# New instruction lists for all engines of a one-core attention and feed-forward block, with three small rewrites

### Which function is being tuned?

```python
xn = layernorm(x)                                   # no weights
q, k, v = split(xn @ W_qkv + b_qkv)                 # W_qkv: 128 x 384
scores = (q @ k.T) / sqrt(128 * 32) * band(32)      # j in (i-32, i]
att = layernorm(scores @ v) * ln_w + ln_b
w = clip(round(W / s), -8, 7) * s                   # s = max|W| / 7
out = x + att + (xn @ w + bias + (xn @ a) @ b)
```

### What does the change do?

The lists of all four engines are written anew: which engine normalises which tile, and in what order each does its work. The waits that the helpers computed now stand in PE's list. For the first four tiles VectorE makes mean * rstd - 1 for each tile in one instruction and normalises with a subtraction, where a shift was made by two instructions for a pair of tiles. VectorE, no longer ScalarE, takes k out of PSUM. The power, its eps and its wait for the last unit are split into two halves. PE has one more filler matmul at the start, and the matmul for the bias column is 128 columns wide in place of 3.

```diff
-        BY_ACT = (1, 0, 2, 5, 12, 19, 22, 20, 25, 26, 28)
-        BY_DVE = (3, 7, 8, 9, 16, 27, 24, 30, 29, 31)
-        BY_POOL = (4, 6, 10, 11, 15, 13, 14, 18, 17, 21, 23)
+        BY_ACT = (4, 11, 15, 14, 23, 20, 27)
+        BY_DVE = (1, 0, 3, 2, 6, 8, 18, 19, 24, 26, 30, 29, 31)
+        BY_POOL = (5, 7, 10, 9, 12, 13, 17, 16, 22, 21, 28, 25)
...
+            def last_second_norm(n):
+                first = (UNITS - 1) * TILES + n * HALF
+                own = slice(first, first + HALF)
+                pool.wait_ge(last_vareps2_ready, n + 1)
+                nc.gpsimd.tensor_tensor(rstd2[:, own], vareps2[:, own], minus_half[:, 0:HALF],
+                                        ALU.pow).then_inc(last_rstd2_ready, 1)
...
-            second_norm(6)
-            add_x(5)
-            last_second_norm()
+            add_x(5)
+            second_norm(6)
+            last_second_norm(0)
+            last_second_norm(1)
             add_x(6)
             add_x(7, 0, 1)
             add_x(7, 1, 1)
...
+            def evacuate_k():
+                dve.wait_ge(qkvT_done, 1)
+                dve.wait_ge(bias_ready, 1)
+                nc.vector.tensor_scalar(qkvT[:, C:2 * C], o_ps[1][:, 0:C], float(C), bias_col[:, 1:2], ALU.mult,
+                                        ALU.add).then_inc(kT_ready, 1)
...
+            def negate_shift(t):
+                dve.wait_ge(rstd_ready, group_of(t) + 1)
+                nc.vector.scalar_tensor_tensor(negated[:, t:t + 1], meanvar[:, t, 0:1], rstd[:, t:t + 1], ones[:, 0:1],
+                                               ALU.mult, ALU.subtract).then_inc(negated_ready, 1)
...
             aggregate(1)
-            first_minus(0)
+            negate_shift(1)
+            negate_shift(0)
             add_eps(1)
-            first_plus(0)
+            normalise(1)
+            normalise(0)
             moments(4)
             moments(5)
             moments(6)
             aggregate(2)
-            first_minus(1)
             moments(7)
             add_eps(2)
-            first_plus(1)
+            evacuate_k()
+            negate_shift(3)
             aggregate(3)
+            negate_shift(2)
+            normalise(3)
+            add_eps(3)
+            normalise(2)
...
+            normalise(18)
...
+            aggregate(7)
+            normalise(19)
+            add_eps(7)
...
             mask_scores(1, 1, 0, 0, 3 * REACH)
             mask_scores(1, 2, 1, 0, 3 * REACH)
-            aggregate(7)
-            add_eps(7)
...
             pe.wait_ge(ones_set, 1)
-            keep_busy(3, o_ps[0])
+            keep_busy(4, o_ps[0])
...
-            nc.tensor.matmul(y_ps[:, 0:3], bqkv_rows[:, :], ident[0:3, 0:3], start=True, stop=True).then_inc(bias_done, 1)
+            nc.tensor.matmul(y_ps[:, 0:C], bqkv_rows[:, :], ident[0:3, :], start=True, stop=True).then_inc(bias_done, 1)
...
             attention_out(1, o_ps[1])
+            scores(1)
             transpose_unit(4)
-            scores(1)
-            project_z(4)
-            mix_tokens(2, sx_ps)
+            pe.wait_ge(sxT_ready, 2)
+            mix_tokens(2, sx_ps)
+            pe.wait_ge(vT_ready, 1)
+            form_wf()
+            project_z(4)
```

More of the change, by code:

```diff
@@ L96, in band_block_kernel @@
         shift = sb("shift", [C, NT])
+        negated = sb("negated", [C, NT])
         xt = sb("xt", [C, NT, C])
@@ L127, in band_block_kernel @@
         pool_chain = sem("pool_chain")
+        constants_set = sem("constants_set")
         s_ps_zeroed = sem("s_ps_zeroed")
@@ L153, in band_block_kernel @@
         first_chain = sem("first_chain")
+        negated_ready = sem("negated_ready")
         shift_dve = sem("shift_dve")
@@ L168, in band_block_kernel @@
         ssq_ready = sem("ssq_ready")
-        vareps2_ready = sem("vareps2_ready")
+        last_vareps2_ready = sem("last_vareps2_ready")
         rstd2_chain = sem("rstd2_chain")
         rstd2_ready = sem("rstd2_ready")
+        last_rstd2_ready = sem("last_rstd2_ready")
         att_ready = sem("att_ready")
@@ L202, in wait_shift @@
             if g < SHIFT_BY_DVE:
-                engine.wait_ge(shift_dve, g + 1)
+                engine.wait_ge(shift_dve, g + 1 - OWN_SHIFT)
             else:
@@ L245, in _ @@
             nc.gpsimd.memset(eps_col[:, :], EPS)
-            nc.gpsimd.memset(inv_rows[:, :], 1.0 / C)
+            nc.gpsimd.memset(inv_rows[:, :], 1.0 / C).then_inc(constants_set, 1)
             def mask_ones():
@@ L265, in inverse_deviation @@
                 own = slice(first, end)
+                if g == 0:
+                    pool.wait_ge(constants_set, 1)
                 pool.wait_ge(vareps_ready, g + 1)
@@ L308, in _ @@
             mask_ones()
+            inverse_deviation(0)
             mask_below()
-            inverse_deviation(0)
             inverse_deviation(1)
+            mask_above()
             inverse_deviation(2)
             inverse_deviation(3)
-            normalise(4)
-            normalise(6)
-            mask_above()
+            normalise(5)
+            normalise(7)
             inverse_deviation(4)
@@ L319, in _ @@
             normalise(10)
-            normalise(11)
+            normalise(9)
             inverse_deviation(5)
             first_shift(5)
-            normalise(15)
+            normalise(12)
             normalise(13)
-            normalise(14)
             inverse_deviation(6)
             first_shift(6)
-            normalise(18)
             normalise(17)
+            normalise(16)
+            normalise(22)
+            inverse_deviation(7)
+            first_shift(7)
             second_norm(0)
             normalise(21)
-            normalise(23)
-            inverse_deviation(7)
-            first_shift(7)
+            second_norm(1)
+            normalise(28)
+            normalise(25)
             add_x(0)
-            second_norm(1)
+            add_x(1)
             second_norm(2)
-            add_x(1)
+            second_norm(3)
             add_x(2)
-            second_norm(3)
+            second_norm(4)
             add_x(3)
-            second_norm(4)
             second_norm(5)
             add_x(4)
+            add_x(5)
             second_norm(6)
-            add_x(5)
-            last_second_norm()
+            last_second_norm(0)
+            last_second_norm(1)
             add_x(6)
@@ L366, in evacuate_q @@
             def evacuate_q():
-                act.wait_ge(qkvT_done, 1)
+                act.wait_ge(qkvT_done, 2)
                 nc.scalar.activation(qkvT[:, 0:C], o_ps[0][:, 0:C], ACT.Identity, scale=float(C),
                                      bias=bias_col[:, 0:1]).then_inc(qT_ready, 1)
[L371 to L374, removed]
             def evacuate_v():
@@ L431, in _ @@
             bias_column()
-            normalise(1)
-            normalise(0)
-            evacuate_k()
+            evacuate_v()
             evacuate_q()
-            normalise(2)
             first_xT(0, tz_ps)
             evacuate_g()
-            evacuate_v()
             first_xT(1, sx_ps)
-            normalise(5)
+            normalise(4)
             first_z(0, tz_ps)
@@ L444, in _ @@
             evacuate_xT(1)
+            normalise(11)
             evacuate_z(1)
+            evacuate_wv()
+            evacuate_a()
             evacuate_xT(2)
-            evacuate_a()
-            evacuate_wv()
             evacuate_sx(0, sx_ps)
-            normalise(12)
+            normalise(15)
+            normalise(14)
             evacuate_z(2)
             evacuate_xT(3)
+            normalise(23)
             evacuate_sx(1, sx_ps)
-            normalise(19)
             evacuate_z(3)
             square_sums(0, o_ps[0])
+            square_sums(1, o_ps[1])
             evacuate_xT(4)
-            normalise(22)
             normalise(20)
+            evacuate_sx(2, sx_ps)
             evacuate_z(4)
-            evacuate_sx(2, sx_ps)
             evacuate_xT(5)
-            square_sums(1, o_ps[1])
-            normalise(25)
             evacuate_wf()
-            normalise(26)
+            evacuate_sx(3, sx_ps)
+            normalise(27)
             evacuate_z(5)
-            normalise(28)
             square_sums(2, o_ps[0])
             evacuate_xT(6)
-            evacuate_sx(3, sx_ps)
+            square_sums(3, o_ps[1])
             evacuate_z(6)
+            evacuate_xT(7)
             evacuate_sx(4, sx_ps)
-            evacuate_xT(7)
-            square_sums(3, o_ps[1])
             evacuate_z(7)
@@ L523, in first_plus @@
                 own = slice(*GROUPS_OF[g])
-                dve.wait_ge(first_chain, g + 1)
+                dve.wait_ge(first_chain, g + 1 - OWN_SHIFT)
                 nc.vector.tensor_scalar(shift[:, own], mr[:, own], 1.0, None, ALU.add).then_inc(shift_dve, 1)
+            def negate_shift(t):
+                dve.wait_ge(rstd_ready, group_of(t) + 1)
+                nc.vector.scalar_tensor_tensor(negated[:, t:t + 1], meanvar[:, t, 0:1], rstd[:, t:t + 1], ones[:, 0:1],
```

(197 more changed lines are left out.)

29 lines of the change are left out of this document (6 added, 23 removed).

### What does the profiler show before the change?

One profiled execution on the slowest core, in us unless ns is written; L12 is line 12 of the kernel. 1 busy time (PEld: TensorE's weight loads), 2 busy tenths in 40 slices (PEclk: granted clock), 3 DMA queues, 4 the chain that ended last, 5 costly groups with the idle time before them and its releaser, 6 DMA issues.

```text
span 54.3 us, 1545 instructions
## 1 busy us (share of the span) xinstructions
PE 48.8 (90%) x544; PEld 41.9 (77%) x544; DVE 40.5 (74%) x170; ACT 30.0 (55%) x111; POOL 37.9 (70%) x66
## 2 busy tenths in 40 slices
PE   2999999999999999999999999999999999998000
PEld 2899795859759678589689869969999999997000
DVE  2769996969999996993998499056588754889800
ACT  0381977344694599469989336857619093600000
POOL 4857598386899884978972967162893979799500
PEclk9999999999999999999999999999999999999995
DMA  0499948940000000000000000606000051238593
GB/s 0 141 289 286 263 110 246 326 140 6 12 0 0 0 0 0 0 12 6 6 0 0 0 12 0 185 8 192 2 12 0 0 160 33 78 115 235 151 281 105
DMA packets 9249, 4.63 MB, mean 85 GB/s; under 512 B 517, under 2 KB 9242, under 8 KB 9242
## 3 DMA queue, kind: packets, MB, share of 16 engines
q1 hardware_dynamic: 8676, 4.21, 26.8%
q10 hardware_dynamic: 566, 0.33, 2.0%
HBM read 2.44 MB, written 2.10 MB: 84 GB/s over the span
## 4 chain that ended last, share of the span: by engine, by line
PE 79%; POOL 6%; DVE 4%; ACT 2%; POOLq 1%; issue 1%; DVEq 0%
PE sx_ps L808 14%; PE tz_ps L749 13%; PE o_ps L822 12%; PE tz_ps L734 7%; PE y_ps L834 7%; PE s_ps L757 6%; POOL att L305 4%; PE o_ps L723 3%; PE tz_ps L723 3%; ACT xtT L413 2%; DVE res_out L563 2%; PE tz_ps L808 2%; POOL rstd L297 2%; PE o_ps L840 2%; DVE att L547 2%; POOLq L44 1%
## 5 line engine op out<-in xcount | busy, mean ns | idle before, releaser
L305 POOL TENSOR_TENSOR att<-att,x_sb 128x512 f32<-128x512 f32 (+1 forms) x9 | 10.3, 1154 | 2.1 <-DVE att L547 2.1
L267 POOL TENSOR_TENSOR rstd<-vareps,minus_half 128x2 f32<-128x2 f32 (+2 forms) x8 | 8.1, 1014 | 3.4 <-DVE vareps L514 3.3
L427 ACT ACTIVATE sq_junk<-o_ps 128x128 f32<-128x128 f32 x30 | 7.9, 280 | 4.1 <-PE o_ps L822 4.1
L808 PEld LDWEIGHTS sx_ps<-sm,xt 128*128 128x128 f32 x56 | 8.2, 190 | 2.1 <-issue 1.8
L547 DVE SCALAR_TENSOR_TENSOR att<-o_ps,rstd,lnw_b 128x128 f32<-128x128 f32 x30 | 8.5, 344 | 1.4 <-POOL rstd L291 1.3
L539 DVE TENSOR_TENSOR sm<-s_ps,mask 128x480 f32<-128x480 f32 (+3 forms) x13 | 6.9, 560 | 2.6 <-PE s_ps L757 2.6
L822 PEld LDWEIGHTS o_ps<-wv_sb,sxT 128*128 128x128 f32 x60 | 7.4, 191 | 1.7 <-ACT sxT L421 0.6
L808 PE MATMUL sx_ps<-sm,xt 128*128 128x160 f32 (+1 forms) x56 | 8.6, 295 | 0.0
L822 PE MATMUL o_ps<-wv_sb,sxT 128*128 128x128 f32 x60 | 8.2, 278 | 0.0
L501 DVE BATCH_NORM_STATS2 stats<-x_sb 128x6 f32<-128x128 f32 x32 | 7.8, 283 | 0.5 <-DMA x_sb<-in_L_attn_x_dram 0.4
L749 PE MATMUL tz_ps<-xtT,g_sb 128*128 128x512 f32 x14 | 7.7, 629 | 0.2
(11 more groups left out here) (115 smaller groups left out, 80.4 us busy)
## 6 DMA issues: line engine op xcount, KB each, us to landing
x_sb<-in_L_attn_x_dram SPq DMA_DIRECT2D x7, 256.0 KB, 4.3
out_dram<-res_out SPq DMA_DIRECT2D x7, 256.0 KB, 2.3
x_sb<-in_L_attn_x_dram SPq DMA_DIRECT2D x2, 128.0 KB, 2.4
wqkv_sb<-in_L_attn_W_qkv_dram ACTq DMA_DIRECT2D x1, 128.0 KB, 2.6
out_dram<-res_out SPq DMA_DIRECT2D x1, 128.0 KB, 2.4
out_dram<-res_out ACTq DMA_DIRECT2D x1, 128.0 KB, 2.3
wqkv_sb<-in_L_attn_W_qkv_dram ACTq DMA_DIRECT2D x1, 64.0 KB, 3.3
wf_raw<-in_L_ffn_kernel_dram SPq DMA_DIRECT2D x1, 64.0 KB, 3.8
```

The lines of the kernel that those rows point to most:

```text
L267: nc.gpsimd.tensor_tensor(rstd[:, own], vareps[:, own], minus_half[:, 0:end - first], ALU.pow).then_inc(rstd_ready, 1)
L305: nc.gpsimd.tensor_tensor(att[:, own, :], att[:, own, :], x_sb[:, own, :], ALU.add).then_inc(resid_ready, 1)
L427: last = nc.scalar.activation(sq_junk[:, t % (2 * TILES), :], bank[:, k * C:(k + 1) * C], ACT.Square, scale=float(C) ** -0.5, accum_out=ss ...
L808: last = nc.tensor.matmul(bank[:, k * C:k * C + queries], xt[:, t, :], sm[:, t, 0:queries], start=(k == 0), stop=(k == TILES - 1 and not h ...
```

### What were the times without the change?

| what | value |
|---|---|
| time, median of 3 runs (lowest, highest) | 56.25 us (55.57, 56.53) |
| the profiled execution's own time, its span | 56.13 us, 54.3 us |
| busy: PE, PE weight loads | 48.8 us (90%), 41.9 us (77%) |
| busy: DVE, ACT, POOL | 40.5 us (74%), 30.0 us (55%), 37.9 us (70%) |
| chain that ended last: PE, POOL, DVE, ACT | 79%, 6%, 4%, 2% |

### What was expected?

The prediction took TensorE to bound the kernel; +0.2 us at its beginning, -0.6 us from stalls between TensorE's groups and +0.1 us at its end made about -0.3 us of 56.25, so 56.0 us, range 55.0 to 57.1 us.

### Did it help?

Change in run time: +1.3%.

The changed kernel is slower: 56.53 us median of 4 runs (56.23 to 57.09) against 55.92 us (55.57 to 56.53) in the same comparison, a ratio of 1.0128 with a 95% interval of 1.0068 to 1.0188. Beside the later experiments, on one chip with them, it was 1.0250 (1.0160 to 1.0339). Ratios leave out runs over 1.5% above the fastest of their kernel; the kernel before spreads widely (55.60 to 57.77 us on that chip, median 56.64), so 7 of its 11 runs there are left out and the ratios compare with its fastest runs. The profiled execution of the changed kernel took 57.09 us, the highest of its four.

A forecast was written before the change was run, and what follows sets the result against it.

The forecast's parts named there:

- start: Kernel's beginning: one more filler costs about 0.55 us, earlier first tiles and delayed gmax and wv return most: +0.2 us.
- middle: Stalls between TensorE's groups: about 2 us in all, of which the new order may recover 0.6 us.
- tail: Kernel's end: last power in two halves takes 1.42 us on GpSimd, first half earlier, add_x(5) before second_norm(6): +0.1 us.
- TensorE sets the time: Whole kernel: TensorE has 79% of the chain of waits, busy almost without a gap from 1 us to 46 us.
- The strongest way to a slower kernel: Before the second batch row's masks: VectorE, with 0.53 us of slack, gets more work; TensorE waits about 1.3 us, for 57.4 us.
- a price for switching shapes: Between TensorE's groups: the switch of shapes likely costs half of about 2 us of stall.

### Why was the prediction wrong?

The main cause of the measured outcome is a fetch of instructions that falls into the last output store. The change made VectorE's list longer, from 186 to 192 instructions with the waits, and with that length one 8 KB packet of the instruction queue is fetched while the last 128 KB go out. One DMA engine's share of the store, 17 packets of 272, waited behind it. The last store then landed 2.9 us after its issue, against 2.3 before. With two implied waits taken out of VectorE's list and nothing else altered, no packet lay in the store, which landed after 1.9 us, and the changed kernel took 56.03 us in place of 57.42 on the same chip; of the 1.5 us between the two profiled executions about 0.95 us lies behind the last sum. The ratio to before went from 1.0250 to 1.0013 (0.9933 to 1.0094). With six idle instructions added to the kernel before, a fourth packet appeared, the last store took 3.1 us, and the kernel was 1.85% slower (0.5% to 3.2%). Without the fetch the change is worth nothing that these runs resolve, and the 0.3 us forecast is inside that interval.

The prediction said 56.0 us, a gain of 0.3 us, from three terms: start, middle and tail. Two steps of it failed: the sum ended with the computation and had no term for the store behind it, and the largest term, -0.6 us for the middle, did not come. Point by point, from the two profiled executions:

- That TensorE sets the time, so that only the start, the stalls and the tail can move the end: this holds for the computation alone, whose last sum ended at 52.05 us against 51.58, 0.47 us later where 0.3 us earlier was forecast. Behind it the output store took 3.35 us against 2.72 to the end of the span, the largest single difference.
- The start, an extra filler matmul against earlier first tiles, put at +0.2 us: unit 1's transposes started 0.48 us later. By an estimate about 0.3 us of that is TensorE's clock, which rose to its full level at 9.27 us against 8.66; in two executions of the changed kernel a rise 0.91 us later went with a start 0.46 us later. That leaves about 0.2 us, as forecast, but not for its reasons alone. The first tiles did not come earlier: the two instructions that make VectorE's first shifts, held by GpSimd's selection on the mask, took 0.65 us for two columns, and tile 0 was ready at 6.09 us in both kernels. k left VectorE at 7.31 us, behind the moments of tiles 4 to 7, so that the matrix g, made of q's and k's weights, started at 7.46 us against 6.83. With k on ScalarE again g started at 7.29 us and unit 1 at 10.63 us, 0.2 us sooner, with the clock rising 0.17 us sooner; the rest was not separated.
- The middle, short stalls between TensorE's groups of which half were thought recoverable, put at -0.6 us: wrong. From the transposes of unit 1 to the end of the fourth feed-forward unit it took 35.29 us against 35.14. The stalls were moved, not removed: the seven products of units 1 to 7 by g take 6.63 us in the chain in place of 7.02, but the seven attention products of units 0 to 6 take 6.87 in place of 6.51, and the product of v's weights, 0.22 us of the start before, is now 0.42 us of the middle. No run measured a price for switching shapes, to which the prediction gave half of the stall.
- The tail up to the last sum, put at +0.1 us: it fell by 0.16 us (5.92 against 6.08). The last power, split into two halves, took 1.36 us, close to the 1.42 us forecast, but the first half began 1.42 us behind the fourth feed-forward unit, where the whole power had begun 1.90 us behind it.
- The strongest way to a slower kernel, VectorE coming 1.3 us late to the masks of the second batch row (its own numbers give 1.2): it didn't happen. The masks ran at 21.63 us against 21.51, and TensorE went from unit 4's transposes (22.11 us) into the mix (22.70 us) without an idle gap.

The measured median lay inside the range of 55.0 to 57.1 us, but the sign was wrong: the kernel is 1.28% slower (0.68% to 1.88%). That it fell inside the range is luck, since the main cause was none of the terms that were weighed.

Why the last store took 1.9 us with the shortened list and 2.3 us before, both without a fetch in it, was not tried; while it went out the queues moved 240 to 311 GB/s before and 344 to 351 with the shortened list, but for its last slices. That difference of about 0.4 us nearly offsets the later end of the computation, which is why the shortened list comes out level with before. That the packet belongs to VectorE's code is argued from the two runs that altered its list alone, and from the nine traces, where it lies in the store with 192 instructions in that list and not with 186 to 191; the trace doesn't name the engine of an instruction packet.

### What carries over to other kernels?

Follow the span to its end, behind the last computation: compare the last store's time to landing and the packets on the instruction queue before and after. Compare the times of equal matmuls at the start too: when TensorE's clock rises differs from one execution to the next, and two profiles can differ by half a microsecond for that alone. When a reordering changes the time by about a microsecond and the chain doesn't explain it, alter the length of one engine's list by a few idle waits, or by waits that are implied anyway, before blaming the order. And an experiment that moves an instruction from one engine to another changes two lists' lengths too: here moving k from VectorE back to ScalarE looked worth 0.8 us, while the chain gained 0.2.

### What was not expected of the hardware?

- One 8 KB packet of the instruction queue, 0.76 us long, held 17 of the 272 packets of a 128 KB store: the store was down to a trickle of 7 to 21 GB/s after 332 GB/s, and landed 2.9 us after its issue, against 1.9 without the packet.
- Two instructions more or less in one list of about 190 decided whether it happened.
- A selection of 0.61 us on GpSimd held a VectorE operation on one column: two such shifts took 0.65 us with it and 0.31 us without.
- The rise of TensorE's clock to its full level moved from 9.27 to 10.17 us between two executions of one kernel, and the start of unit 1 with it by 0.46 us.
